# A four-stage graph network on one core: the repeated-source test of the first loop moves from the vector engine to the matrix product, and its counting work is regrouped

## The chip, the cores and the metric

The kernel runs on one core of a Trainium2 chip, as one launch. The metric is the device time of an execution in microseconds. A core has five engines that run their own instruction streams and meet only at semaphores: PE (matrix products, with its weight loads listed as PEld), DVE (vector), ACT (scalar), POOL (GpSimd) and SP (which only issues transfers). Each stream runs in its written order, so an instruction that waits holds up everything behind it on its engine.

## The reference

Four graph layers run over 3125 nodes with 128 features and 53125 edges, sorted by destination. Only the first one and a count table are touched here:

```python
# x <- relu(layernorm(x)) feeds each layer (pre-norm)
def _L0_gnn_ref(x, rows, cols, vals, W, b):
    gathered = vals[:, None] * x[cols]
    neighbor = jax.ops.segment_sum(gathered, rows, num_segments=N)
    combined = jnp.concatenate([x, neighbor], axis=1)
    out = combined @ W.T + b
    norm = jnp.sqrt(jnp.sum(out * out, axis=1, keepdims=True))
    return out / jnp.maximum(norm, EPS)
```

In the kernel the rows are gathered by destination and added at the source. The layers that follow (a message network with a segment maximum, two attention layers, two mean layers) come after the loop in question. They use the count table K, which holds how many edges run between each pair of nodes, and which the same first loop builds.

## The kernel before

**The first loop** ("the round loop") has 44 rounds. A round does two independent things at once.

*Ten steps of the scatter.* A step takes 128 edges. `pick(s)` on PE (L1245) multiplies a one-hot of the destinations, `dst_hot`, with the window of node rows in `HN`, which gives a row for each edge. ACT copies that with the edge weight as scale into `picked` (L577). `add_up(s)` on PE (L1256) multiplies `src_row`, the matrix that says which edges of the step have the same source, with `picked`: each edge's row now holds the sum over all edges with its source. ACT copies the result to `rows` (L586). POOL then issues an indirect transfer (L501) that adds the 128 rows to a table `sum_d[t]` in HBM at the rows named by `index`. There are five tables, one for each step of a half, t = s % 5. An indirect transfer may not name a row twice. So an edge that has an earlier edge with its source in the same step is sent to a spare row above N. DVE finds these: `earlier_ones(s)` (L832) multiplies `src_row` with a triangular matrix and accumulates along the row into `again`. `indices(half)` (L838, L843) turns five such columns into indices. `destinations` (L817) and `sources` (L823) make the one-hots of five steps at a time.

*Thirteen counts.* `count_hots(j)` on DVE makes two one-hots in f16 for 128 edges: `khot` with 500 columns (L850) and `slohot` with 125 (L851). PE multiplies them (L1263), ACT copies the product to `cnt` (L594), and `add_counts(j)` on DVE (L859) adds it into a window of `K`. Before the second count DVE reads 13 window numbers from SBUF into registers (`windows_of`, L807), and PE reads 10 (L1267).

**What sets the order** is the order written out in the code. All engines go over slots j = 0..12: count j, then `pick(j-2)`, then `add_up(j-3)`. `add_counts(j-2)` follows the hots of j, and the last two adds of a round stand at its end. `rows` has five slots, so a row of step s is written only when the transfer of step s-5 has landed. SP reloads `dst_hot` and `src_row` of a half (L312, L313) when the sums that read them are done and the indices of that half were made.

**After the loop** SP writes parts of K away (`step_aside`), waits until the five tables have landed, and reads them back. PE goes on at L1212, when a part of K is out.

## Time and profile before

| | us |
|---|---|
| median of 3 runs | 3449.99 (3446.93 to 3453.83) |
| the profiled execution | 3453.56 |
| its span, first to last instruction | 3451.8 |
| first indirect transfer of the loop issued | 140.60 |
| last one issued | 1139.77 |
| stages after the loop | from about 1142 to the end |

The profiled execution is 3.6 us above the median. The loop takes some 29% of the span. A row of a grouped view names line, engine, operation and tiles, then the busy time and the mean of one, then the idle time of the engine just ahead of these instructions with what released it. A row of the timeline begins with the start time and the duration. "issue" is time in which the engine waited for nothing that the profile shows.

### The profile page before, as it was taken

To read this page: it belongs to the slowest core of one execution; us is meant where nothing else is said; L and a number is where in the kernel's file an instruction comes from. 1 tells how busy PE (TensorE), PEld (TensorE's weight loads), DVE (VectorE), ACT (ScalarE), POOL (GpSimd) and SP (SyncE) were. 2 spreads that over 40 slices of the span, in tenths; PEclk is the share of its full clock that TensorE was granted. 3 is DMA by queue.
4 is the path that set the end of the run, shared out by engine and by line. 5 is a ranking of instruction groups with operands and counts; after the bars stand their busy time and mean duration, and the time that the engine had idled before them with its cause. 6 is when DMAs were issued, how large, how long until landed. Compare 5 with 4: busy or idle time off the path is not lost.

```text
span 3451.8 us, 57757 instructions
## 1 busy us (share of the span) xinstructions
PE 1981.8 (57%) x11848; PEld 1603.5 (46%) x11849; DVE 2446.8 (71%) x5674; ACT 1427.9 (41%) x3083; POOL 1313.7 (38%) x1102
## 2 busy tenths in 40 slices
PE   0355565555555138888888730587068611882978
PEld 0233444434443126666666620476057511772867
DVE  7777777777777245666666569699979777997333
ACT  0355555555555113333333320587068611882111
POOL 5267766676666106667767300111011100110000
PEclk9977777677666568999999965799579855996989
DMA  6145445554445934454555260001000200003001
GB/s 169 32 83 91 88 83 84 87 90 84 86 81 90 180 88 127 135 135 137 135 134 137 73 158 0 24 25 26 0 27 23 46 0 15 23 15 60 0 1 37
DMA packets 231553, 251.40 MB, mean 73 GB/s; under 512 B 24850, under 2 KB 167318, under 8 KB 230004
## 3 DMA queue, kind: packets, MB, share of 16 engines
q1 hardware_dynamic: 136756, 183.00, 19.5%
q0 software_dynamic: 78688, 59.77, 12.9%
q10 hardware_dynamic: 16060, 8.00, 0.9%
q8 instruction: 27, 0.44, 0.1%
q14 instruction: 22, 0.18, 0.0%
HBM read 189.53 MB, written 61.15 MB: 73 GB/s over the span
## 4 chain that ended last, share of the span: by engine, by line
issue 18%; DVE 15%; PE 13%; POOL 7%; DMA 5%; ACT 2%; DVEq 1%; POOLq 0%; SPq 0%; ACTq 0%; PEldq 0%
POOL U L476 7%; PE PS L1407 5%; DVE U L1050 5%; DVE U L1057 4%; DMA U<-p_d,index 4%; PE PS L1378 3%; PE PS L1293 1%; DVE U L1028 1%; PE PS L1221 1%; ACT U L679 1%; PE PS L1362 1%; DVE U L1070 1%; PE PS L1302 0%; PE PS L1212 0%; PE PS L1294 0%
## 5 line engine op out<-in xcount | busy, mean ns | idle before, releaser
L501 POOL DMA_INDIRECT sum_d<-U,index x440 | 700.8, 1593 | 354.4 <-ACT U L586 207.6
L1378 PE MATMUL PS<-U 125*125 (+1 forms) x3750 | 513.5, 290 | 149.8 <-POOL U L527 77.0
L1378 PEld LDWEIGHTS PS<-U 125*125 125x125 f32 x3750 | 458.4, 196 | 205.1 <-issue 171.0
L1263 PE MATMUL PS<-wts,U 128*125 128x500 f16 x572 | 308.6, 540 | 355.6 <-DVE U L851 349.9
L476 POOL DMA_INDIRECT U<-p_d,index x440 | 426.2, 969 | 192.1 <-issue 101.0
L594 ACT ACTIVATE U<-PS 125x500 f16<-125x500 f32 x572 | 337.2, 590 | 390.4 <-PE PS L1263 370.4
L527 POOL TENSOR_TENSOR U<-U,K 125x625 f32<-125x625 f32 x75 | 116.2, 1549 | 856.9 <-ACT U L682 478.1
L1050 DVE SCALAR_TENSOR_TENSOR U<-U 125x625 f32<-125x625 f32 x375 | 388.6, 1051 | 44.0 <-PE PS L1378 24.7
L679 ACT ACTIVATE U<-U 125x625 f32<-125x625 f32 x375 | 302.2, 806 | 77.8 <-DVE U L1050 77.7
L850 DVE TENSOR_SCALAR wts<-keys,U 128x500 f16<-128x500 f16 x572 | 242.3, 424 | 112.6 <-issue 112.1
L859 DVE TENSOR_TENSOR K<-K,U 125x500 f16 x572 | 235.5, 412 | 121.5 <-ACT U L594 117.4
L1263 PEld LDWEIGHTS PS<-wts,U 128*125 128x125 f16 x572 | 94.0, 164 | 466.2 <-DVE U L851 360.8
L682 ACT ACTIVATE U<-U 125x625 f32<-125x625 f32 x375 | 272.0, 725 | 11.9
L1256 PE MATMUL PS<-wts,U 128*128 128x128 f32 x880 | 215.2, 333 | 95.3 <-ACT wts L577 95.3
L1028 DVE SCALAR_TENSOR_TENSOR U<-K,U 125x1600 f32<-125x1600 f32 (+1 forms) x150 | 263.4, 1838 | 0.0
L1057 DVE TENSOR_TENSOR U<-U,K 125x625 f32<-125x625 f32 x300 | 240.2, 802 | 10.7 <-ACT U L682 10.7
L538 ACT ACTIVATE U<-PS 128x625 f32<-128x625 f32 (+5 forms) x91 | 44.2, 577 | 470.4 <-PE PS L1364 374.2
L1293 PE MATMUL PS<-ident,U 128*128 128x128 f32 x880 | 194.0, 302 | 78.0 <-DMA U<-p_d,index 69.5
L632 ACT ACTIVATE K<-PS,bcol 128x512 f32<-128x512 f32 x110 | 75.6, 687 | 392.8 <-PE PS L1294 392.8
L1407 PE MATMUL PS<-U,K 125*125 125x257 f16 (+1 forms) x1250 | 188.4, 312 | 82.8 <-DVE U L1132 58.6
L1245 PE MATMUL PS<-U 125*128 x880 | 228.7, 351 | 0.0
L1256 PEld LDWEIGHTS PS<-wts,U 128*128 128x128 f32 x880 | 167.7, 237 | 113.3 <-ACT wts L577 109.8
(190 smaller groups left out, 3588.3 us busy)
## 6 DMA issues: line engine op xcount, KB each, us to landing
U<-dl_d SPq DMA_DIRECT2D x88, 320.0 KB, 3.7
U<-src_d SPq DMA_DIRECT2D x88, 320.0 KB, 4.5
K<-dl_d SPq DMA_DIRECT2D x110, 256.0 KB
K<-pen_d SPq DMA_DIRECT2D x110, 256.0 KB
U<-rows_d SPq DMA_DIRECT2D x15, 625.0 KB, 3.9
sum_d<-U,index POOLq DMA_INDIRECT x440, 3.4
U<-p_d,index POOLq DMA_INDIRECT x440, 3.0
k_d<-K SPq DMA_DIRECT2D x5, 1400.0 KB
```

The source lines that it names most:

```text
L476: pool.indirect_dma_start(dst, None, rows, bass.IndirectOffsetOnAxis(ap=index, axis=0)).then_inc(sem, 16)
L501: pool.indirect_dma_start(sum_d[t], bass.IndirectOffsetOnAxis(ap=index[:, n:n + 1], axis=0), rows[:, t, :], None, compute_op=ALU.add).then ...
L594: nc.scalar.activation(cnt[0:P, j % 3, :], PS[0:P, 4 + j % 2, 0:W * Q], ACT.Copy)\
L679: nc.scalar.activation(zs[0:P, c, :], zs[0:P, c, :], ACT.Relu, bias=cols[0:P, 10, bass.ds(b, 1)])\
L682: nc.scalar.activation(zs[0:P, c, :], zs[0:P, c, :], ACT.Exp, scale=-1.0).then_inc(sig("exp_ready"), 1)
L1028: v_.scalar_tensor_tensor(macc_att[0:P, d0:d1], K[0:P, bass.ds(b, 1), d0:d1].rearrange("p a d -> p (a d)"), cols[0:P, 2, bass.ds(b, 1)], m ...
L1050: v_.scalar_tensor_tensor(zs[0:P, i, :], AB[g % 2][0:P, 0, :], cols[0:P, 9, bass.ds(q * GROUP + i, 1)], AB[g % 2][0:P, 1, :], ALU.add, ALU ...
L1057: v_.tensor_tensor(zs[0:P, i, :], zs[0:P, i, :], K[0:P, bass.ds(q * GROUP + i, 1), g * GC:(g + 1) * GC].rearrange("p a d -> p (a d)"), ALU ...
L1256: mmul(PS[:, 6 + s % 2, 0:D], src_row[half][:, t * EDGES:(t + 1) * EDGES], picked[:, s % 2, :], start=True, stop=True).then_inc(sig("summe ...
L1263: mmul(PS[0:P, 4 + j % 2, 0:W * Q], slohot[:, j % 2, 0:P], khot[:, j % 2, :], start=True, stop=True)\
L1378: last = mmul(PS[0:P, 3 + w, 0:D + 1], zs[0:P, i, w * P:(w + 1) * P], rows, start=first, stop=False, skip_group_check=True)
L1407: last = mmul(PS[0:P, 3 + w, 0:size], K[0:P, b, bass.ds(g * GC + w * P, P)], hs[0:P, b, 0:size], start=b == 0, stop=b == W - 1)
```

## The change

- **Repeated sources.** The triangular matrix and `earlier_ones` go. `picked` gets a 129th column with the constants 3^(63-e), one for each edge e of the step. `add_up` sums it along with the features, so column 128 of `rows` is the sum of 3^(63-e) over the edges with that source. It is over 2.1 x 3^(63-p) for edge p exactly if an earlier one has its source. `indices` compares the five columns of a half at once. It now reads what PE and ACT made, so it waits for `rows_ready`.
- **Ten row slots.** `rows` has ten slots: step s waits for the transfer of step s-10.
- **lo one-hots in two batches.** `slohot` is made by `lo_hots` for 7 and for 6 counts at once.
- **Order.** PE and ACT go over the ten steps: `pick(s)`, one or two counts, `add_up(s)`, with `SLOT_COUNTS = (2,1,1,1,2,1,1,1,2,1)`. The window reads stand at the head of a round. On DVE the adds lag two counts over the end of a round, the indices of half 0 stand at step 6, those of half 1 at step 1 of the next round. The first round is written out ahead of the loop.
- **Smaller ones.** SP no longer waits for `index_ready`. A third slot of `khot` and a third PSUM bank serve count 12. `SRC` is converted in one piece after the loop, and the prologue turns 12 blocks where it turned 16.

```diff
-        rows = take(TABLES, D)
-        slohot = take(2, 128, dt=f16)
-        cnt = take(3, W * Q, dt=f16)
+        rows = take(GCN_STEPS, D + 1)
+        cnt = take(4, W * Q, dt=f16)
...
-                    sp.wait_ge(sig("index_ready"), r * 2 + half)
...
-                    act.wait_ge(tabled[s % TABLES], r * 32 + 16 * (s // TABLES + 2))
-                    nc.scalar.activation(rows[:, s % TABLES, :], PS[:, 6 + s % 2, 0:D], ACT.Copy)\
+                    act.wait_ge(tabled[s % TABLES], r * 32 + 16 * (s // TABLES + 1))
+                    nc.scalar.activation(rows[:, s, :], PS[:, 6 + s % 2, 0:D + 1], ACT.Copy)\
                         .then_inc(sig("rows_ready"), 1)
...
+                j = 0
+                for s in range(GCN_STEPS):
+                    picked_copy(s)
+                    for _ in range(SLOT_COUNTS[s]):
+                        count_copy(j)
+                        j += 1
+                    row_copy(s)
...
-                def earlier_ones(s):
...
-                    v_.scalar_tensor_tensor(bias[:, 1 + t, :], src_row[half][:, t * EDGES:(t + 1) * EDGES], 1.0, earlier,
-                                            ALU.mult, ALU.mult, accum_out=again[:, t:t + 1]).then_inc(sig("again_made"), 1)
...
+            def indices(r, half):
+
+                dve.wait_ge(sig("rows_ready"), r * GCN_STEPS + ((half + 1) * TABLES + 2))
+                v_.tensor_scalar(again, rows[:, half * TABLES:(half + 1) * TABLES, D], order[:, 1:2], spare,
+                                 ALU.is_gt, ALU.mult).then_inc(sig("spare_made"), 1)
...
+            def lo_hots(r, batch):
+
+                j0, j1 = BATCHES[batch]
+                m = r * CNT_PER_ROUND
+                if not isinstance(r, int):
+                    dve.wait_ge(sig("csum_ready"), m + (j1 - CNT_PER_ROUND + 2))
+                v_.tensor_tensor(slohot[:, batch, 0:j1 - j0, :], keys[:, 0:P].unsqueeze(1).to_broadcast([128, j1 - j0, P]),
+                                 SLO[:, bass.ds(m + j0, j1 - j0)].unsqueeze(2).to_broadcast([128, j1 - j0, P]),
+                                 ALU.is_equal)
...
+                for s in range(GCN_STEPS):
+                    if s == 0:
+                        destinations(r, 0)
+                        sources(r, 0)
+                        lo_hots(r, 0)
+                        cwindow = windows_of(CIK, 0, CNT_PER_ROUND - 2, QW - 1) if first else \
+                            windows_of(CIK, r * CNT_PER_ROUND + (-2), CNT_PER_ROUND, QW - 1)
+                    if s == 1 and not first:
+                        indices(r + (-1), 1)
+                    if s == 3:
+                        destinations(r, 1)
+                        sources(r, 1)
+                    if s == 4:
+                        lo_hots(r, 1)
+                    if s == 6:
+                        indices(r, 0)
+                    for _ in range(SLOT_COUNTS[s]):
+                        count_hots(r, j)
+                        if not first:
+                            add_counts(r, j - 2, cwindow[j])
...
+                for s in range(GCN_STEPS):
+                    pick(s)
+                    for _ in range(SLOT_COUNTS[s]):
+                        count(j)
+                        j += 1
+                    add_up(s)
```

The first place is the head of a round on DVE. Before, it stands from `sources` of half 0 (L823) over the first two `earlier_ones` and the window read to the hots of the second count:

```order
L823 TENSOR_TENSOR U<-U 128x640
L825 ISA
L832 SCALAR_TENSOR_TENSOR bias,rowv<-U,wts 128x128 [waits index_ready,same_ready]
L832 SCALAR_TENSOR_TENSOR bias,rowv<-U,wts 128x128
L807 ISA
L807 TENSOR_LOAD U
L850 ISA [waits csum_ready]
L850 TENSOR_SCALAR wts<-keys,U 128x500
L851 ISA
L851 TENSOR_SCALAR U<-keys,U 128x125
```

Now the same head, with `sources` at L842, the first batch of lo one-hots at L864, the window read at L826, and the first hot and add at L871 and L879:

```order
L836 TENSOR_SCALAR U<-U,pidx 125x640 [waits edges_in0]
L842 ISA
L842 TENSOR_TENSOR U<-U 128x640
L863 ISA
L864 ISA [waits csum_ready]
L864 TENSOR_TENSOR bias<-keys,U 128x875
L826 ISA
L826 TENSOR_LOAD U
L870 REGISTER_ALU
L871 ISA [waits csum_ready]
L871 TENSOR_SCALAR wts<-keys,U 128x500
L879 ISA [waits cnt_added,cnt_copied]
```

The window read still stands ahead of nearly all counts of a round, now ahead of the first one too, and a tensor-by-tensor comparison of 875 columns has come in front of it.

The second place is the middle of a round on PE. Before, a count, the pick of the next step and the sum of this step follow each other:

```order
L1263 MATMUL PS<-wts,U 125x500 [waits cnt_copied,chot_ready]
L1245 ISA [waits picked_copied,dst_hot_ready]
L1245 MATMUL PS<-U 128x128
L1254 REGISTER_ALU [waits same_ready]
L1256 MATMUL PS<-wts,U 128x128 [waits rows_ready,picked_copied]
L1261 REGISTER_ALU
L1263 MATMUL PS<-wts,U 125x500 [waits cnt_copied,chot_ready]
```

Now pick, count and sum are of one step, at L1286, L1305 and L1297:

```order
L1286 ISA [waits picked_copied,dst_hot_ready]
L1286 MATMUL PS<-U 128x128
L1303 REGISTER_ALU
L1305 MATMUL PS<-wts,bias 125x500 [waits cnt_copied,chot_ready]
L1295 REGISTER_ALU [waits same_ready]
L1297 MATMUL PS<-wts,U 128x129 [waits rows_ready,picked_copied]
```

The rows read alike, but the sum at L1256 belonged to the step before the pick above it, and the one at L1297 belongs to the same step, with ACT's copy between them.

The third place is the second half of a round on DVE. Before, the indices of half 1 are made from `again` alone:

```order
L832 SCALAR_TENSOR_TENSOR bias,rowv<-U,wts 128x128
L837 REGISTER_ALU
L838 TENSOR_SCALAR rowv<-rowv 128x5 [waits again_made]
L843 TENSOR_TENSOR index<-rowv,U 128x5 [waits tabled2,tabled3,tabled1,tabled4,tabled0,spare_made]
L859 ISA [waits cnt_added,cnt_copied]
L859 TENSOR_TENSOR K<-K,U 125x25x20
```

Now the indices of half 0 at step 6, at L848 and L854, stand between the add and the hot of two counts:

```order
L879 TENSOR_TENSOR K<-K,U 125x25x20
L847 REGISTER_ALU
L848 TENSOR_SCALAR rowv<-U,rowv 128x5 [waits rows_ready]
L850 ISA
L853 REGISTER_ALU [waits spare_made]
L854 TENSOR_TENSOR index<-rowv,U 128x5 [waits tabled3,tabled2,tabled4,tabled1,tabled0]
L870 REGISTER_ALU
L871 ISA [waits csum_ready]
```

DVE now waits there for ACT's fifth row copy of the half.

## Rows read from the trace of the kernel before

**Rows 1.** Grouped view of POOL in the loop, 131 to 1142 us:
```profile
L501 POOL DMA_INDIRECT sum_d<-U,index x440 | 700.8, 1593 | 354.4 <-ACT U L586 207.6 <-issue 146.7
```
**Rows 2.** Timeline of POOL: start, duration, instruction, idle time before it and releaser
```profile
140.60 1.74 POOL L501 DMA_INDIRECT sum_d<-U,index  x1 [54.44 <-issue]
...
620.97 1.55 POOL L501 DMA_INDIRECT sum_d<-U,index  x1 [4.56 <-ACT U L586]
...
1139.77 1.55 POOL L501 DMA_INDIRECT sum_d<-U,index  x1 [0.30 <-issue]
```
**Rows 3.** The loop, 131 to 1142 us, busy by engine, granted clock, DMA share:
```profile
131.00:1142.00 1011.00, 572.29 (x2332) 408.22 (x2332) 746.77 (x2948) 539.29 (x1452) 700.79 (x440) 0.72 0.50 86
```
**Rows 4.** Grouped view of the loop's DVE instructions, 131 to 1142 us:
```profile
L850 DVE TENSOR_SCALAR wts<-keys,U 128x500 f16<-128x500 f16 x572 | 242.3, 424 | 112.6 <-issue 112.1 <-DVE K L801 0.4
L859 DVE TENSOR_TENSOR K<-K,U 125x500 f16 x572 | 235.5, 412 | 121.5 <-ACT U L594 117.4
...
L851 DVE TENSOR_SCALAR U<-keys,U 128x125 f16<-128x125 f16 x572 | 149.1, 261 | 0.0
...
L832 DVE SCALAR_TENSOR_TENSOR bias<-U,wts 128x128 f32<-128x128 f32 x440 | 113.6, 287 | 3.0
...
L823 DVE TENSOR_TENSOR U<-U 128x640 f32<-128x640 f32 x88 | 71.5, 813 | 0.0
L817 DVE TENSOR_SCALAR U<-U,pidx 125x640 f32<-125x640 f32 x88 | 49.7, 565 | 0.0
L832 DVE DVE_READ_ACCUMULATOR bias<-U,wts 128x1 f32 x440 | 34.7, 79 | 0.0
```
**Rows 5.** Grouped view of the loop's ACT instructions, 131 to 1142 us:
```profile
L594 ACT ACTIVATE U<-PS 125x500 f16<-125x500 f32 x572 | 337.2, 590 | 390.4 <-PE PS L1263 370.4 <-DVE K L859 10.8
...
L577 ACT ACTIVATE wts<-PS,U 128x128 f32<-128x128 f32 x440 | 162.3, 369 | 1.4
L586 ACT ACTIVATE U<-PS 128x128 f32<-128x128 f32 x440 | 123.0, 280 | 94.0 <-DMA sum_d<-U,index 90.5 <-PE PS L1256 2.7
```
**Rows 6.** Timeline, the window read's gap on DVE in two rounds:
```profile
134.38 0.35 DVE L850 TENSOR_SCALAR wts<-keys,U 128x500 f16<-128x500 f16 x1 [1.11 <-issue]
...
614.55 0.35 DVE L850 TENSOR_SCALAR wts<-keys,U 128x500 f16<-128x500 f16 x1 [2.72 <-issue]
```
**Rows 7.** Timeline, hand-overs between PE and ACT:
```profile
607.72 0.37 ACT L577 ACTIVATE wts<-PS,U 128x128 f32<-128x128 f32 x1
...
608.14 0.49 PE L1256 MATMUL PS<-wts,U 128*128 128x128 f32 x2 [2.03 <-ACT wts L577]
...
615.14 0.68 PE L1263 MATMUL PS<-wts,U 128*125 128x500 f16 x1 [4.11 <-DVE U L851]
...
615.94 0.59 ACT L594 ACTIVATE U<-PS 125x500 f16<-125x500 f32 x1 [4.21 <-PE PS L1263]
```
**Rows 8.** Timeline, a sum on PE at either clock:
```profile
603.64 0.39 PE L1256 MATMUL PS<-wts,U 128*128 128x128 f32 x2
...
620.24 0.64 PE L1256 MATMUL PS<-wts,U 128*128 128x128 f32 x2
```
**Rows 9.** Three stretches of a round, columns as in rows 3:
```profile
611.00:613.00 2.00, 0.03 (x1) 0.00 (x0) 0.79 (x5) 0.59 (x1) 1.68 (x1) 0.50 0.94 246
...
619.00:621.00 2.00, 2.00 (x9) 1.92 (x9) 1.97 (x8) 1.93 (x6) 0.03 (x1) 0.50 0.00 0
...
623.00:625.00 2.00, 1.26 (x8) 0.71 (x6) 1.88 (x11) 1.82 (x6) 1.70 (x2) 1.00 0.39 33
```
**Rows 10.** Timeline, a transfer on POOL issued while a comparison runs on DVE:
```profile
177.92 0.81 DVE L823 TENSOR_TENSOR U<-U 128x640 f32<-128x640 f32 x1
178.01 2.13 POOL L501 DMA_INDIRECT sum_d<-U,index  x1 [0.30 <-issue]
```
**Rows 11.** DMA issues of the page: KB each, median us to landing
```profile
U<-src_d SPq DMA_DIRECT2D x88, 320.0 KB, 4.5
```
**Rows 12.** Timeline, PE's first work after the loop:
```profile
1161.08 4.96 PE L1212 MATMUL PS<-ident,U 125*128 125x125 f32 x25 [29.41 <-DMA k_d<-K]
```

More of the change, by code:

```diff
@@ L569, in _ @@
                                                   for i, dst in enumerate((KEY, SLO))])
+            act.wait_ge(sig("consts_in"), 96)
+            for n in range(2):
+                nc.scalar.activation(picked[:, n, D:D + 1], order[:, 0:1], ACT.Copy)
+            act.wait_ge(sig("tables_zero"), BOTH * 3 * TABLES)
             with act.Fori(0, GCN_ROUNDS) as r:
```

161 lines of the change are left out of this document (77 added, 84 removed).

## The prediction

> **What bounds the kernel now.** The change touches only the first loop, so I read in this order: POOL in the grouped view, POOL in the timeline, then the busy shares of the loop, then the waits of the other engines, and last what lies behind the loop.
>
> POOL issues 440 indirect transfers. They take 700.8 us, 1593 ns each, and POOL is idle for 354.4 us ahead of them, 54.4 of it ahead of the first one [rows 1, 2]. From the first issue at 140.60 to the end of the last at 1139.77 + 1.55 = 1141.3 it is 1000.7 us, or 22.7 us a round. Even where nothing holds POOL, 0.30 us lie between two transfers [rows 2]: 439 x 0.30 = 132 us. So of the 354.4 us idle, 354.4 - 54.4 - 132 = 168 us are real waits, mostly one of 4.56 us in a round for ACT's first row copy [rows 2]. POOL's own floor is 700.8 + 132 = 833 us, or 18.9 us a round. That is the most important number here: **no cut on the other engines is worth more than 168 us** at these durations.
>
> No other engine is full: DVE is busy for 746.8 of 1011 us, ACT for 539.3, PE for 572.3 at a mean granted clock of 0.72 [rows 3]. What makes the wait is the way the engines are coupled. ACT may not write a row before the transfer five steps back has landed, and waits 90.5 us for that [rows 5]. Behind ACT stand its count copies, and DVE waits 117.4 us for them at its adds [rows 4]. A DVE that is late starts the next round late, and at its head DVE reads 13 window numbers, with an idle gap of 2.72 us, in one round of four only 1.11 us [rows 6] (the grouped view has 112 us of it [rows 4]). In that gap POOL runs out of rows.
>
> **The change part by part.**
>
> *Ten row slots.* A row of step s now waits for the transfer ten steps back, issued 18.9 us earlier at POOL's best rate. The same wait cost ACT 90.5 us with five slots. Its removal, with the adds that no longer drain the pipe at the end of a round, is what can close POOL's 168 us. POOL would then be next in line, as its own bound.
>
> *DVE.* Removed: 440 products with the triangle and their accumulator reads, 113.6 + 34.7 us, and 572 lo one-hots, 149.1 us [rows 4]. That is 297 us of durations. The durations of the rows shown add up to 897 us where the engine is busy for 747 with two small kinds more, since they overlap, so I count 0.8 of it: 238 us. Added: 88 batches. The nearest row of the same form is the comparison of `sources`, 640 columns in 813 ns, beside a product of 128 columns in 287 ns, which is 1.03 ns a column. So 875 columns take 1.05 us and 750 take 0.93 us. The other end is the add, 500 columns of f16 in 412 ns, 0.82 ns a column, which gives 0.72 and 0.62 us [rows 4]. I take the first, as only that one has a scalar spread over the columns, so 44 x 1.98 = 87 us. DVE ends at 747 - 238 + 87 = 596 us busy, and with 112 us of window reads 708 us, 16.1 us a round. That is below POOL's 18.9. With the cheaper batches it is 15.4.
> The Trainium skill speaks to this ("Vector Engine (DVE) Microarchitecture Reference", section on performance modes): a two-source operation with one element read again and again as a source ran at one element a cycle, though both sources are 2 bytes wide. By that rule the batches get the first price, and the batching as such gains next to nothing. No row here shows such an operation in f16.
>
> *The batches against POOL.* A transfer whose issue falls into a `sources` comparison takes 2.13 us where most take 1.55 [rows 10]. The comparison ends at 178.73 and the transfer 1.41 us later, so the transfer stood still for 0.58 us. Some 18 transfers of the loop are like that. The batches are comparisons of the same kind, and POOL is now always at work. If they fall anywhere, one of 1.05 us meets the start of a transfer with a chance of 1.05 / 1.89 and holds it for half its length: 0.29 us. One of 0.93 us gives 0.23 us. That makes 0.52 x 44 = 23 us on POOL, the bound engine. From below it is 0, if they fall between starts, from above 44 x 1.98 = 87 us, if each holds a transfer for its whole length. I take 20, near the even spread.
> The Trainium skill has this as a lock ("SBUF — State Buffer", section on the two separate sides): GpSimd and a vector operation with two inputs in SBUF share a port pair, and whoever comes first holds it for the whole instruction. By that rule the change puts new long locks in the way of the engine that bounds. The row agrees, and the 20 us are from it; without the rule or the row the sum would be 20 us lower.
>
> *PE and ACT.* ACT's work stays: 13 count copies of 590, 10 of 369 and 10 of 280 ns a round [rows 5]. New is that pick, ACT's copy and sum of one step follow each other with only the counts between. From ACT's copy to the sum it is 0.05 us, and from PE to ACT 0.12 us [rows 7]. A step then takes copy 0.37 + 0.05 + sum 0.39 + 0.12 + row copy 0.28 = 1.21 us at the high clock (2.4 GHz, granted share 1.00) and 1.46 us with a sum of 0.64 us at the low one (1.2 GHz, 0.50) [rows 8, 9]. The other circle, pick, copy, sum, next pick, has at the low clock at most 0.64 + 0.12 + 0.37 + 0.05 + 0.64 = 1.82 us. I take 1.6. A round before starts at the low clock after PE stood idle at its head, and is at the high one some 8 us later [rows 9]. I expect the same again.
> The round of this ring: head on DVE 0.57 + 0.81 + 1.05 + 2.72 = 5.2 us [rows 4, 6], then 2.2 us to the first row copy (two hots, a count of 0.68, a copy of 0.59, the sum and its copy, partly beside each other), nine more steps of 1.21 to 1.6 with 0.6 us for the slots of two counts, and the next head begins some 1.5 us before the last of them. That is 17.4 us all at the high clock, 20.9 all at the low one, 19.1 half and half; one short window read in four takes off 0.4. So 18.7, against POOL's 18.9 + 0.5 = 19.4. The ring has a slack of 0.7 us a round on average, and ten slots smooth the rest. Its share I set at 4 us in all, bounded by 0 and 44 x (20.5 - 19.4) = 48.
>
> *The indices* are the same two small operations a half, but wait for ACT's fifth row. Behind the wait at step 6 stand DVE's hots of count 8, for which PE would wait. PE has step 5 to do meanwhile, 1.2 to 1.6 us, about what the indices and the hots need. Those of half 1 wait for rows long made. If that cover is gone, it costs a few tenths of a us a round, within the 48.
>
> *Smaller ones.* The first transfer comes later, since a batch and the full window read now stand ahead of it: 3 us. SP issues its reloads by the sums alone; they take 4.5 us to land [rows 11], and half 0's are asked for after step 4, some 5 steps ahead of their use, 6 to 8 us, so they are hidden. If they came 1 us late each round the ring would have 19.7. After the loop PE waits for K to be out [rows 12] while the last transfers land beside it. DVE's last two adds have another window read of some 3 us ahead of them, but POOL ends later still, as before. The prologue's shorter turns and the conversion of `SRC`, a single pass, I cost at nothing: the memset of K and the message stage's own start cover them; bare they are under 1 us each.
>
> *The sum.* POOL's stretch: 833 + 20 + 4 = 857 us, started 3 us later, so it ends at 140.6 + 3 + 857 = 1000.6 in place of 1141.3. That is 141 us less. The profiled execution would take 3453.6 - 141 = 3313 us. It lay 3.6 us above the median, so I forecast **3309 us**.
>
> **The rivals.**
> *The ring at PE's low clock bounds.* For it: PE still idles at the head of each round, and steps are more serial, so PE is less dense within them. Against it: the clock came back in every round before. It gives 20.5 to 20.9 us a round, so 44 x 20.7 = 911 us and 3453.6 - 1000.7 + 911 + 3 - 3.6 = 3363 us; with half of it 3335.
> *POOL at its bare rate.* If the batches miss the transfers' starts and most take 1.55 us, POOL needs 440 x 1.85 = 814 us, which gives 3453.6 - 1000.7 + 814 + 3 - 3.6 = 3266 us. The even spread speaks against it.
> *Slower: the serial step.* In the slots of two counts ACT's second count copy of 0.59 us stands ahead of the row copy, and if nothing covers it the step is 2.4 us at the low clock, the others 1.82. Nine steps are then 17.5, the round 5.2 + 2.2 + 17.5 - 1.5 = 23.4 us, which with the late start gives 3450 + 44 x 0.7 + 3 = 3484 us. It decides once nine steps take more than 16.8 us, 1.87 each. Against it: ACT took no more than its own durations wherever it had work queued, and DVE has 3 us a round to spare.
> *It doesn't do what it says.* The waits for landed transfers return in another form (the indices need the same landings), and POOL idles as before: 3450.
>
> **How the numbers follow.** POOL bound with held transfers, 3290 to 3330: 0.52. The ring at the low clock in part or whole, 3330 to 3365: 0.23. POOL at its bare rate, 3262 to 3290: 0.17. Unchanged: 0.03. Slower: 0.05. The range 3268 to 3352 leaves out the slower and the unchanged case, a half of the ring's upper half and the lowest edge, 2 in 10. A measurement of this kernel can tell 0.2% from no change. Faster 0.92, same 0.03, slower 0.05.
>
> **What would show it.** POOL's transfers should stand at gaps of 0.30 us nearly throughout, with a mean duration of 1.6 to 1.65 us and more of those over 1.8 us, and the loop's 440 should span some 857 us. The batches should take 1.05 and 0.93 us. ACT's row copies should wait for no transfer. DVE should show idle time at the indices or at the count copies, 2 to 3 us a round. If POOL still idles for more than 1 us at the head of rounds, the ring bounds, and the granted clock there decides by how much. The prediction is wrong if the window read's gap has grown, if a reload lands late, or if the transfers' mean duration leaves 1.55 to 1.7 us.

## The result: 3.8% faster, close to the forecast

| | us |
|---|---|
| before, median of 4 runs | 3451.39 (3446.93 to 3453.83) |
| after, median of 4 runs | 3319.80 (3319.09 to 3320.99) |
| ratio after to before, 95% interval | 0.9622 (0.9609 to 0.9636) |
| the profiled execution of after | 3319.97, span 3318.2 |
| forecast | 3309, range 3268 to 3352 |

The median of before is that of four runs now; it was 3449.99 of three when the forecast was made. The change takes off 131.6 us, and 133.6 us of the span. I go through the profile in the order of the prediction. First POOL, in the grouped view of the loop, 125 to 1040 us, to be held against [rows 1]:

```profile
L511 POOL DMA_INDIRECT sum_d<-U,index x440 | 736.2, 1673 | 204.6 <-issue 92.2 <-ACT U L601 76.7 <-DMA sum_d<-U,index 30.2
```

The idle time fell from 354.4 to 204.6 us, and the transfers themselves grew from 700.8 to 736.2 us. POOL's timeline shows what kind of idle time is left (start, duration, instruction, idle before it and releaser):

```profile
143.58 1.89 POOL L511 DMA_INDIRECT sum_d<-U,index  x1 [57.48 <-ACT U L601]
...
606.67 1.55 POOL L511 DMA_INDIRECT sum_d<-U,index  x1 [0.30 <-issue]
608.52 2.65 POOL L511 DMA_INDIRECT sum_d<-U,index  x1 [0.30 <-issue]
611.48 1.55 POOL L511 DMA_INDIRECT sum_d<-U,index  x1 [0.30 <-issue]
...
1006.40 1.55 POOL L511 DMA_INDIRECT sum_d<-U,index  x1 [0.30 <-issue]
1012.94 1.54 POOL L511 DMA_INDIRECT sum_d<-U,index  x1 [4.99 <-DMA sum_d<-U,index]
1019.62 1.55 POOL L511 DMA_INDIRECT sum_d<-U,index  x1 [5.13 <-DMA sum_d<-U,index]
1025.36 1.54 POOL L511 DMA_INDIRECT sum_d<-U,index  x1 [4.19 <-issue]
```

57.5 us lie ahead of the first transfer and 439 gaps of 0.30 us, some 132 us, between the others. The last three transfers wait 13.4 us beyond that. Added up transfer by transfer, what is left of the 168 us of real waits is **0.2 us**. POOL works without a break from the first transfer to the last but three.

The whole loop, 125 to 1028 us, columns as in [rows 3]:

```profile
125.00:1028.00 903.00, 613.29 (x2332) 390.38 (x2332) 628.57 (x1586) 549.80 (x1452) 736.18 (x440) 0.74 0.57 101
```

DVE fell from 746.8 to 623.1 us: 5.5 of the 628.6 us are the end of a memset ahead of the loop, which the earlier start of this stretch takes in. PE rose from 572 to 613, and its mean granted clock is 0.74 where it was 0.72. A round starts at the low clock and is at the high one later, as in [rows 9] (same columns):

```profile
603.00:605.00 2.00, 1.26 (x4) 0.56 (x4) 1.44 (x5) 0.53 (x2) 1.70 (x2) 0.50 1.00 270
...
613.00:615.00 2.00, 1.33 (x7) 0.78 (x7) 1.50 (x6) 1.64 (x6) 1.58 (x2) 1.00 0.80 118
```

The other engines, grouped view of the same stretch:

```profile
L864 DVE TENSOR_TENSOR bias<-keys,U 128x875 f16<-128x875 f16 x44 | 46.8, 1064 | 0.0
L864 DVE TENSOR_TENSOR bias<-keys,U 128x750 f16<-128x750 f16 x44 | 41.2, 936 | 0.0
L879 DVE TENSOR_TENSOR K<-K,U 125x500 f16 x572 | 238.4, 417 | 116.1 <-ACT U L609 113.6 <-issue 0.6 <-DVE K L879 0.2
L871 DVE TENSOR_SCALAR wts<-keys,U 128x500 f16<-128x500 f16 x572 | 207.5, 363 | 81.6 <-issue 46.5 <-PE PS L1305 24.8
...
L601 ACT ACTIVATE U<-PS 128x129 f32<-128x129 f32 x440 | 123.2, 280 | 127.1 <-DMA sum_d<-U,index 77.0 <-PE PS L1297 41.1
L1286 PE MATMUL PS<-U 125*128 x880 | 231.2, 354 | 109.7 <-issue 86.7 <-DVE U L836 22.9
```

The two batches cost 1064 and 936 ns. DVE's gap at the window read fell from 112 to 46.5 us. ACT's row copies still wait 77.0 us for landed transfers, and this time it costs nothing: they wait because the ring of PE, ACT and DVE has run ahead and filled POOL's ten slots.

Last, what follows the loop. SP writes K away once DVE's last add is done, and PE waits for that [rows 12] (timeline of after):

```profile
999.14 17.46 SPq L299 DMA_DIRECT2D k_d<-K  x8
...
1028.27 4.96 PE L1253 MATMUL PS<-ident,U 125*128 125x125 f32 x25 [32.37 <-DMA k_d<-K]
```

PE starts 1161.08 - 1028.27 = 132.8 us earlier. The same write-out of before:

```profile
1133.28 17.15 SPq L288 DMA_DIRECT2D k_d<-K  x8
```

That is 134.1 us later than now, while POOL's last transfer ends only 1141.3 - 1026.9 = 114.4 us earlier. So the saving of the span, 133.6 us, goes by K's write-out and not by POOL's end. The kernels of the experiments bear it out: in all of them, from the start of the write-out to the end of the span it is 2311.6 to 2319.3 us (before 2318.5, after 2319.1), while from POOL's end it is anything from 2286 to 2306 us (before 2310.5, after 2291.3).

### The profile page after: what moved, and what is told of

Read it like the earlier page. It is cut to its first block, busy times and chain, and to the rows that moved or that the text cites. A ratio compares the mean times of both kernels' runs of the same rounds, so it can differ in the third digit from the quotient of the medians.

```text
span 3318.2 us, 55733 instructions
## 1 busy us (share of the span) xinstructions
PE 2023.6 (61%) x11844; PEld 1588.7 (48%) x11845; DVE 2325.3 (70%) x4311; ACT 1437.2 (43%) x3081; POOL 1346.9 (41%) x1102
## 3 DMA queue, kind: packets, MB, share of 16 engines
q0 software_dynamic: 78688, 59.77, 13.2%
## 4 chain that ended last, share of the span: by engine, by line
issue 19%; DVE 15%; PE 14%; POOL 9%; DMA 4%; ACT 2%; DVEq 1%; POOLq 0%; SPq 0%; ACTq 0%; PEldq 0%
POOL U L486 8%; PE PS L1452 6%; DVE U L1091 5%; DVE U L1098 4%; PE PS L1423 4%; DMA U<-p_d,index 3%; ACT U L698 1%; DVE U L1069 1%; PE PS L1262 1%; PE PS L1338 1%; PE PS L1407 1%; DVE U L1111 1%; POOL index L522 0%; DMA U<-o_d 0%; PE PS L1253 0%
## 5 line engine op out<-in xcount | busy, mean ns | idle before, releaser
L511 POOL DMA_INDIRECT sum_d<-U,index x440 | 736.2, 1673 | 204.6 <-issue 92.2
L1297 PE MATMUL PS<-wts,U 128*128 128x129 f32 x880 | 270.7, 399 | 139.5 <-ACT wts L592 124.8
L609 ACT ACTIVATE U<-PS 125x500 f16<-125x500 f32 x572 | 322.3, 586 | 30.0 <-PE PS L1305 28.9
L1297 PEld LDWEIGHTS PS<-wts,U 128*128 128x128 f32 x880 | 174.6, 245 | 310.7 <-ACT wts L592 308.6
L879 DVE TENSOR_TENSOR K<-K,U 125x500 f16 x572 | 238.4, 417 | 116.1 <-ACT U L609 113.6
L1286 PE MATMUL PS<-U 125*128 x880 | 231.2, 354 | 109.7 <-issue 86.7
L1305 PE MATMUL PS<-wts,bias 128*125 128x500 f16 x572 | 272.3, 511 | 25.0 <-DVE wts L871 22.7
L871 DVE TENSOR_SCALAR wts<-keys,U 128x500 f16<-128x500 f16 x572 | 207.5, 363 | 81.6 <-issue 46.5
L549 ACT ACTIVATE U<-PS 128x625 f32<-128x625 f32 (+4 forms) x87 | 43.5, 584 | 472.2 <-PE PS L1409 374.2
L1286 PEld LDWEIGHTS PS<-U 125*128 125x128 f32 x880 | 183.5, 258 | 120.9 <-issue 120.4
L592 ACT ACTIVATE wts<-PS,U 128x128 f32<-128x128 f32 x440 | 162.8, 370 | 180.9 <-PE PS L1286 177.3
```

The lines of the kernel that those rows point to most:

```text
L511: pool.indirect_dma_start(sum_d[t], bass.IndirectOffsetOnAxis(ap=index[:, n:n + 1], axis=0), rows[:, n, 0:D], None, compute_op=ALU.add).th ...
L609: nc.scalar.activation(cnt[0:P, count_slot(j, 3), :], PS[0:P, count_bank(j), 0:W * Q], ACT.Copy)\
L1286: mmul(PS[:, 2 + s % 2, 0:D], dst_hot[half][0:P, t * EDGES:(t + 1) * EDGES], HN[0:P, bass.ds(window[s], 1), :].rearrange("p a d -> p (a d) ...
L1297: mmul(PS[:, 6 + s % 2, 0:D + 1], src_row[half][:, t * EDGES:(t + 1) * EDGES], picked[:, s % 2, :], start=True, stop=True).then_inc(sig("s ...
L1305: mmul(PS[0:P, count_bank(j), 0:W * Q], slohot[:, batch, j - BATCHES[batch][0], :], khot[:, count_slot(j, 2), :], start=True, stop=True)\
```

## The experiments

The theory after the result: POOL bounds the loop, the ten slots brought it there, and the batches hold its transfers. The rivals: the ring still sets the pace, the gain is from a lighter DVE, or the longer transfers have another cause. Each kernel was timed beside the kernel before, whose medians were 3448.5 to 3450.0 us. "After" in an edit means the changed kernel. POOL's line is that of the grouped view of the loop each time, and "real waits" are its idle time beyond 0.30 us, without that ahead of the first and of the last three transfers.

**Were the ten slots needed?** After, with five row slots again:

```diff
-        rows = take(GCN_STEPS, D + 1)
+        rows = take(TABLES, D + 1)
...
-                    act.wait_ge(tabled[s % TABLES], r * 32 + 16 * (s // TABLES + 1))
-                    nc.scalar.activation(rows[:, s, :], PS[:, 6 + s % 2, 0:D + 1], ACT.Copy)\
+                    act.wait_ge(tabled[s % TABLES], r * 32 + 16 * (s // TABLES + 2))
+                    nc.scalar.activation(rows[:, s % TABLES, :], PS[:, 6 + s % 2, 0:D + 1], ACT.Copy)\
```

> The changed kernel with five row slots in place of ten; all else as changed, and the output is complete. Theory A (POOL at its own rate bounds the round, and ten slots keep it fed): the indices of a half now need all five rows of it, so with five slots the rows of a half can only be written as the transfers of the half before land, and POOL stands idle at each half for a landing (3.5 us), a row copy and the indices, 4 to 5 us twice a round. That is 8 to 10 us a round, 3320 + 44 x 9 = 3670 to 3760 us, slower than the kernel before. Theory B (the ring of DVE, PE and ACT sets the round and POOL merely follows): little depends on the slots, at most 2 us a round, below 3410 us.

Measured: 3675.9 us (3674.2 to 3677.3), 1.066 of before (1.064 to 1.067). Grouped view, 125 to 1400 us:

```profile
L511 POOL DMA_INDIRECT sum_d<-U,index x440 | 693.2, 1575 | 590.6 <-DVE index L854 474.5 <-issue 88.4 <-ACT U L601 27.7
...
L601 ACT ACTIVATE U<-PS 128x129 f32<-128x129 f32 x440 | 122.9, 279 | 600.1 <-DMA sum_d<-U,index 598.6 <-PE PS L1297 1.5
```

That is at the lower end of theory A. ACT waits 598.6 us for landings and POOL 474.5 us for indices that need ACT's rows. The new source test closes a circle: the indices of a half need its five rows, and with five slots these need the landed transfers of the half before. With ten slots the circle is cut. So without the slots the rest of the change loses. The other way round, **before, with ten slots and nothing else** (the sources share their bytes to make room):

```diff
-        rows = take(TABLES, D)
+        rows = take(GCN_STEPS, D)
...
-                    act.wait_ge(tabled[s % TABLES], r * 32 + 16 * (s // TABLES + 2))
-                    nc.scalar.activation(rows[:, s % TABLES, :], PS[:, 6 + s % 2, 0:D], ACT.Copy)\
+                    act.wait_ge(tabled[s % TABLES], r * 32 + 16 * (s // TABLES + 1))
+                    nc.scalar.activation(rows[:, s, :], PS[:, 6 + s % 2, 0:D], ACT.Copy)\
```

> The kernel before with ten row slots in place of five and nothing else of the change, but for what makes room for them (sources kept as floats and converted in one pass after the loop, the lo one-hots in another tile). Output complete. ACT's 90 us of waits for landings should go. If the slots alone carry the gain, since POOL is then fed at its own rate: 3290 to 3320 us. If DVE's work and the adds that drain the pipe at the end of a round bound it then, as I expect (DVE is busy for 17 us of a round, reads windows for 2.4 and waits through the drain): 21 to 21.5 us a round, 3365 to 3400 us.

Measured: 3360.3 us (3359.5 to 3360.8), 0.974 (0.973 to 0.976), with

```profile
L501 POOL DMA_INDIRECT sum_d<-U,index x440 | 694.3, 1578 | 272.0 <-issue 150.0 <-ACT U L587 115.6 <-DMA sum_d<-U,index 6.4
...
L587 ACT ACTIVATE U<-PS 128x128 f32<-128x128 f32 x440 | 123.9, 282 | 0.0
```

The wait of 90.5 us [rows 5] is gone, POOL's real waits are halved to 84 us, and two thirds of the change's gain, 89 us, are there, slightly more than the expected 49 to 84.

**Is POOL the bound?** If it is, time taken off DVE gains nothing. After, with the window numbers read once ahead of the loop, so that its counts go to other windows of K:

```diff
-                        cwindow = windows_of(CIK, 0, CNT_PER_ROUND - 2, QW - 1) if first else \
-                            windows_of(CIK, r * CNT_PER_ROUND + (-2), CNT_PER_ROUND, QW - 1)
...
+            cwindow = windows_of(CIK, 0, CNT_PER_ROUND, QW - 1)
```

> The changed kernel, with DVE's window numbers read into registers once ahead of the loop instead of in each round, so that counts are added in the wrong windows of K and the attention and mean layers compute on a wrong count table; the amount of work is the same. It takes some 1.5 to 2 us of idle time a round from DVE. Theory A (POOL is full): nothing reaches the end, 3308 to 3325 us, a few us either way by how the batches then fall on the transfers. Theory B (the ring still has a share in the bound): up to 44 x 1.8 = 80 us less, 3240 to 3290 us.

Measured: 3312.2 us (3310.8 to 3314.7), within theory A. All that the read cost DVE is worth 7.6 us, and POOL's line is nearly that of after:

```profile
L511 POOL DMA_INDIRECT sum_d<-U,index x440 | 733.1, 1666 | 205.3 <-issue 95.9 <-ACT U L601 76.7 <-DMA sum_d<-U,index 30.2
```

The same on the ten-slot version of before, where POOL still idled at the head of a round:

```diff
+            cwindow = windows_of(CIK, 0, CNT_PER_ROUND, QW - 1)
...
-                    if j == 0:
-                        cwindow = windows_of(CIK, r * CNT_PER_ROUND, CNT_PER_ROUND, QW - 1)
```

> The kernel before with ten row slots (3360 us, with 84 us of real waits left on POOL), and DVE's window numbers read once ahead of the loop, so that counts are added in the wrong windows of K; the amount of work is the same. If the head of the round on DVE is what leaves POOL without rows there, the 84 us go: the read takes 2.8 us in three rounds of four and 1 us in the fourth, 103 us in all, more than the 84, so POOL is full at 833 us and the time is 3275 to 3290 us. If the drain at the end of a round is the cause instead, POOL's waits stay over 50 us: 3330 to 3360 us.

Measured: 3295.1 us (3292.8 to 3295.5), 65 us less than with the read.

```profile
L501 POOL DMA_INDIRECT sum_d<-U,index x440 | 710.0, 1614 | 195.0 <-issue 157.3 <-DMA sum_d<-U,index 14.3 <-ACT U L587 13.9
```

The real waits fell from 84 to 0.7 us, with the drain at the end of a round still in place. So **without the read at the head, POOL no longer starves**, as the prediction had it. Whether any other work of that size taken off DVE would have done the same was not tried. But the transfers got longer by 16 us in sum: once POOL hardly idles, more of its starts fall into DVE's work.

**What do the batches cost?** After, with the lo one-hots made one per count again:

```diff
+                b, i = (0, j) if j < 7 else (1, j - 7)
+                v_.tensor_scalar(khot[:, count_slot(j, 2), :], keys[:, :], KEY[:, bass.ds(m, 1)], None, ALU.is_equal)
+                v_.tensor_scalar(slohot[:, b, i, :], keys[:, 0:P], SLO[:, bass.ds(m, 1)], None, ALU.is_equal)\
...
-                        lo_hots(r, 0)
...
-                    if s == 4:
-                        lo_hots(r, 1)
```

> The changed kernel with the lo one-hots made one per count again, by the operation with a column of scalars, in place of the 88 batches; all else as changed, output complete. DVE's work is about equal: 88 batches of 1.06 and 0.94 us against 572 short ones that take some 0.16 us each beside their neighbours. Theory A (POOL bounds, and long comparisons on DVE hold up its transfers): the mean of a transfer falls from 1673 ns to 1600 to 1620 ns, those of 2.65 us vanish, and the time falls by 440 x 0.06 = 25 us, 3290 to 3302 us. Theory B (the ring bounds): within 10 us of 3320. If DVE was nearer to its limit than thought, it is slower, up to 3350.

Measured: **3284.4 us** (3282.1 to 3287.6), 0.952 (0.951 to 0.953). It is the best version of this study, 35.4 us ahead of after and 4.8% ahead of before, and a little better than expected.

```profile
L511 POOL DMA_INDIRECT sum_d<-U,index x440 | 703.2, 1598 | 202.6 <-issue 95.4 <-DVE index L854 67.5 <-ACT U L601 26.0
```

The transfers are 33.0 us shorter in sum, the idle time hardly moves. DVE is busy for 662 us in the loop in place of 623 and the kernel is faster. Is it the batch's length on DVE or its two operands in SBUF? After, with the ramp operand of the batches copied to PSUM once:

```diff
-                v_.tensor_tensor(slohot[:, batch, 0:j1 - j0, :], keys[:, 0:P].unsqueeze(1).to_broadcast([128, j1 - j0, P]),
+                v_.tensor_tensor(slohot[:, batch, 0:j1 - j0, :], PS[:, 1, 0:P].unsqueeze(1).to_broadcast([128, j1 - j0, P]),
```

> The changed kernel with the batches of lo one-hots as they are, but their first operand, the ramp 0 to 124, is read from a PSUM bank that nothing else uses, where it is written once ahead of the loop. Output complete. The run with single lo one-hots came to 3284 us and brought the mean of a transfer from 1673 to 1598 ns. Theory A (a DVE operation with both inputs in SBUF holds a port that POOL's transfer needs at its start): with one input in PSUM the hold is gone though DVE works as long as before, so the mean falls to 1600 ns and the time to 3283 to 3297 us. Theory B (what hurts is a lump of 1 us on DVE that delays hots, indices and so the feed of POOL): nothing changes, 3313 to 3327 us.

Measured: 3297.7 us (3292.7 to 3303.2), 22 us less than after. The median is 0.7 us above the range of the operands' theory and far from the other; the mean of a transfer came to 1623 ns, not to 1600.

```profile
L864 DVE TENSOR_TENSOR bias<-PS,U 128x875 f16<-128x875 f32 x44 | 46.8, 1063 | 0.0
L864 DVE TENSOR_TENSOR bias<-PS,U 128x750 f16<-128x750 f32 x44 | 41.0, 932 | 0.0
...
L511 POOL DMA_INDIRECT sum_d<-U,index x440 | 714.1, 1623 | 204.9 <-issue 101.1 <-ACT U L601 72.5 <-DMA sum_d<-U,index 23.8
```

The batches take as long as ever, and the transfers are 50 ns shorter, 22.1 us in sum, about the whole gain. The transfers of 2.3 us and more, 20 in after, are all gone; of 1.8 to 2.3 us there are 29, where after has 16. So **for the batches it is the place of the operands that holds POOL, not how long DVE is busy.** How such a hold looks is seen in after, with the two engines side by side:

```profile
608.50 0.41 DVE L879 TENSOR_TENSOR K<-K,U 125x500 f16 x1
608.52 2.65 POOL L511 DMA_INDIRECT sum_d<-U,index  x1 [0.30 <-issue]
608.83 0.93 DVE L864 TENSOR_TENSOR bias<-keys,U 128x750 f16<-128x750 f16 x1
```

The batch ends at 609.76 and the transfer 1.41 us later, at 611.17. That is the 1.41 us of [rows 10]. The transfer stood still for 2.65 - 1.55 = 1.10 us, more than the batch's own 0.93, so the add ahead of the batch, with two operands in SBUF too, held it as well. The prediction knew only one hold for each transfer. The same two operations in this run, with the batch's operand in PSUM:

```profile
210.75 0.41 DVE L879 TENSOR_TENSOR K<-K,U 125x500 f16 x1
210.78 1.80 POOL L511 DMA_INDIRECT sum_d<-U,index  x1 [0.30 <-issue]
211.08 0.94 DVE L864 TENSOR_TENSOR bias<-PS,U 128x750 f16<-128x750 f32 x1
```

The transfer ends at 212.58, which is 1.42 us after the add's end at 211.16. The batch runs beside it until 212.02 and doesn't hold it.

The 1.41 us make it possible to say what held each long transfer. In after, 170 of the 192 transfers of over 1.62 us end 1.41 us (within 0.03) after some DVE operation ends; with 1.31 us in place of 1.41 it would be 3. The number of these transfers by that operation:

| DVE operation that ends 1.41 us before | after | ramp in PSUM | ramp and sources in PSUM | single lo one-hots | single, sources in PSUM |
|---|---|---|---|---|---|
| the batches | 25 | 0 | 0 | - | - |
| `sources` | 46 | 34 | 0 | 24 | 0 |
| the adds | 86 | 83 | 74 | 27 | 27 |
| `destinations`, one input | 7 | 9 | 6 | 46 | 47 |
| the 500-column hots, one input | 6 | 14 | 16 | 38 | 44 |

(The third and the fifth of these kernels follow below.) In all four cases, an operation that gets one of its two operands from PSUM has no long transfer behind it any more. Of the 29 transfers of 1.8 to 2.3 us here, 17 stand behind an add and 8 behind `sources`, which both still have two operands in SBUF. The last two rows point to operations with a single input in SBUF that hold transfers too, so two inputs would not be the whole condition; no run tested that. The Trainium skill's lock ("SBUF — State Buffer", section on the two separate sides) names two inputs in SBUF, against a GpSimd operation that reads SBUF, and besides that operations in a two-port mode. It doesn't say whether an indirect transfer counts as such a read, and no trace shows the mode; for the operations with two inputs these runs agree with it, if the transfer counts.

After, with each batch made twice:

```diff
+                for again_ in range(2):
+                    ins = v_.tensor_tensor(slohot[:, batch, 0:j1 - j0, :], keys[:, 0:P].unsqueeze(1).to_broadcast([128, j1 - j0, P]),
```

> The changed kernel with each batch of lo one-hots made twice in a row, output complete. It adds 1.06 + 0.94 us to DVE's round. Theory A (holds on POOL's port, POOL bound): each second batch holds a transfer as often and as long as the first did, which by the difference to the single ones is some 35 us for all, so 3345 to 3365 us, with a mean of 1740 to 1760 ns for a transfer and more of over 2.6 us. Theory C (DVE has no slack left): the 2 us reach the end whole, 3320 + 88 = 3400 to 3415 us.

Measured: 3352.0 us (3348.4 to 3353.2), 32 us more than after, the time that the holding theory gave, but not by its way:

```profile
L511 POOL DMA_INDIRECT sum_d<-U,index x440 | 735.7, 1672 | 231.1 <-issue 105.8 <-DVE index L854 66.8 <-ACT U L601 42.6
```

The mean is 1672 ns where 1740 or more were expected, and instead POOL has real waits of 28.6 us. DVE is some 90 us busier, the ring has no slack left, and POOL idles. The match of the time was luck, and the run says nothing for the theory of holds; it says that the ring was within 2 us a round of bounding.

Two more runs tried to take away further holds. First the kernel with the ramp in PSUM, now with the sources' float operand in a PSUM bank too (count 12 shares another count's bank):

```diff
-                v_.tensor_tensor(same, same, SRCF[:, bass.ds(r * GCN_STEPS + half * TABLES, TABLES)].unsqueeze(2)
+                v_.tensor_tensor(same, same, PS[:, 1, bass.ds(r * GCN_STEPS + half * TABLES, TABLES)].unsqueeze(2)
```

> The changed kernel with the batches, the ramp in one PSUM bank and the float sources in another, so that neither long comparison has both inputs in SBUF; count 12 shares the bank of counts 0, 2 and so on and count 0 waits for its copy. Output complete. The ramp alone gave 3298 us and 1624 ns a transfer, of which 29 still took 1.8 to 2.3 us. Theory A (holds by operands): those go, 1595 to 1605 ns, 3283 to 3290 us, level with the single one-hots. Without a hold by sources: 3295 to 3300 us.

Measured: 3292.2 us (3289.0 to 3293.5), between the two expectations. The mean of a transfer is 1608 ns. There are none of 2.3 us and more, but 36 of 1.8 to 2.3 us. No transfer stands behind a `sources` comparison any more, and 30 of the 36 stand behind an add. Then the same line on the version with single lo one-hots:

> The changed kernel with the lo one-hots made one per count again, and the float sources that the comparison of 640 columns reads kept in a PSUM bank, so that no long DVE operation with two inputs in SBUF is left. Output complete. Theory A: of the 1598 ns a transfer took with single lo one-hots, the 88 comparisons of sources hold some 25 to 30, so 1570 ns, 440 x 0.028 = 12 us less than 3284: 3268 to 3278 us, unless something else is due by then. Theory B (no hold by operands): 3280 to 3288 us, or a little more as an operand from PSUM may make the comparison longer.

Measured: 3284.9 us (3283.3 to 3286.4), no gain over its 3284.4.

```profile
L511 POOL DMA_INDIRECT sum_d<-U,index x440 | 698.7, 1588 | 201.6 <-issue 90.7 <-DVE index L854 70.2 <-ACT U L601 24.5
```

POOL's transfers are 4.5 us shorter in the profile, and the median is not lower; the spread of either kernel's runs is 3 to 5 us and can hide that. The expectation of 12 us missed: by the 1.41 us, the 24 transfers behind `sources` were 5.1 us too long in sum, and they are gone. What is left stands mostly behind `destinations`, the hots and the adds (118 of 124). Nothing was run against those holds.

**What were the other parts worth?** After, with the adds of a round drained at its end, as before:

```diff
-                        if not first:
-                            add_counts(r, j - 2, cwindow[j])
-                        elif j > 1:
+                        if j > 1:
...
+                for n in range(2):
+                    add_counts(r, CNT_PER_ROUND - 2 + n, cwindow[CNT_PER_ROUND - 2 + n])
```

> The changed kernel, but the last two adds of a round stand at the round's end again and no longer lag into the next one. DVE then waits at the end of each round for ACT's copy of count 12, 1.5 to 2 us. Theory A (POOL bounds, the ring has slack): 0 to 1 us a round reaches the end, 3320 to 3360 us, and POOL's idle time grows by that. Theory B (the ring bounds): the whole 1.5 to 2 us a round, 3385 to 3410 us.

Measured: 3312.3 us (3310.8 to 3314.0), 7.5 us *faster* than after, below either expectation.

```profile
L511 POOL DMA_INDIRECT sum_d<-U,index x440 | 703.3, 1598 | 230.0 <-issue 99.3 <-ACT U L601 75.8 <-DVE index L854 36.6
```

POOL has real waits of 27.5 us again, mostly 1.4 us at a time for the indices behind the window read, and its transfers are 33 us shorter. With its starts shifted by that, only 1 transfer ends 1.41 us after a batch, where 25 did. The lag of the adds took away 27 us of waits and brought 33 us of holds.

After, with the product with the triangle back in place of the weighted column's comparison (ten slots, the order and the batches stay; four of its five results a half go to a PSUM bank):

```diff
-                dve.wait_ge(sig("rows_ready"), r * GCN_STEPS + ((half + 1) * TABLES + 2))
-                v_.tensor_scalar(again, rows[:, half * TABLES:(half + 1) * TABLES, D], order[:, 1:2], spare,
+                dve.wait_ge(sig("again_made"), r * GCN_STEPS + (half + 1) * TABLES)
+                v_.tensor_scalar(again, again, 0.0, spare,
...
+                    for t in {2: (0, 1), 3: (2,), 4: (3,), 5: (4,), 7: (5, 6), 8: (7, 8), 9: (9,)}.get(s, ()):
+                        earlier_ones(r, t)
```

> The changed kernel with the product with the triangle and its accumulator reads back on DVE (ten a round, one or two a step), and the indices made from them; PE's 129th column is still computed and not read. Output complete. It adds 10 x (0.29 + 0.08) us to DVE's round less overlaps, some 3 us. Theory A with DVE's slack of 2 to 3 us used up: DVE becomes the bound, 20.5 to 21.5 us a round against some 19.7, so 3355 to 3400 us, and POOL idles again. If DVE has more slack than that: 3320 to 3335 us, and then the repeated-source change was not needed once the rest was made.

Measured: 3310.7 us (3308.7 to 3311.8), 9 us faster than after, where both expectations had it slower or equal.

```profile
L514 POOL DMA_INDIRECT sum_d<-U,index x440 | 727.6, 1654 | 206.6 <-issue 105.3 <-DVE index L857 64.5 <-DMA sum_d<-U,index 18.6
```

440 products more on DVE, which is busy for 698 us in place of 623, and POOL's real waits are 1.3 us. DVE had room for them all. The transfers are 8.6 us shorter with other chance meetings: 79 of 1.8 to 2.3 us, none of 2.3 us or more. So the change's title part, the new test for repeated sources, gained nothing in this order.

**What are the 0.30 us between two transfers?** With POOL as the bound they are 132 us. The version with single lo one-hots, with the wait for the indices once a half and the wait for the row dropped, which the indices imply:

```diff
-                        pool.wait_ge(sig("rows_ready"), k + 3)
+                        if t == 0:
+                            pool.wait_ge(sig("index_ready"), r * 2 + (half + 2))
...
-                        pool.wait_ge(sig("index_ready"), r * 2 + (half + 2))
```

> The changed kernel with single lo one-hots, and POOL waits for the indices only once a half and no longer for the rows, which the indices wait for themselves; before each transfer it waits for the landing in that table alone. Output complete. It asks whether the 0.30 us between two transfers is the price of the three waits. If it is, two waits and their register arithmetic less take 0.1 to 0.2 us, 440 x 0.15 = 66 us at full POOL, bounded by DVE's 0.9 of the round: 3240 to 3265 us. If the 0.30 us belong to the transfer instruction itself: 3280 to 3288 us.

Measured: 3285.0 us (3281.7 to 3285.6), no gain. Its timeline:

```profile
600.04 1.55 POOL L511 DMA_INDIRECT sum_d<-U,index  x1 [0.30 <-issue]
601.89 1.55 POOL L511 DMA_INDIRECT sum_d<-U,index  x1 [0.30 <-issue]
```

The 0.30 us are there with one wait ahead of a transfer (two ahead of the first of a half) as with three. They belong to the transfer, or to something that these runs don't touch.

## Why the prediction was right, and where its steps were off

**The bound was right.** "No cut on the other engines is worth more than 168 us": of the 168, all but 0.2 went, and then POOL set the pace: taking the window read off DVE gained 7.6 us in all, and shorter transfers gained 35 though DVE had more work. That ten slots are what opens the way is shown from both sides, by 89 us gained alone and 356 us lost without them.

**The whole, worked out from the runs:**

| from | to | us |
|---|---|---|
| before, 3449.1 | ten slots alone, 3360.3 | -88.8 |
| ten slots alone, 3360.3 | all of the change but the batches, 3284.4 | -75.9 |
| all but the batches, 3284.4 | after, 3319.8 | +35.4 |

The kernel before was 3448.5 to 3451.4 us beside the different kernels, so a row is good to some 3 us. The middle row is the 84 us of waits at the head of the rounds, closed by the new order, less some longer transfers. Which of the order, the lag and the lighter DVE closes them is not settled: undoing the lag brought 27.5 us of waits back and undoing the lighter DVE 1.3, and neither cost time, but beside the batches, whose holds change with every shift. No run has both undone, or either without the batches.

**The hold on the transfers was mis-sized.** This is the term that failed: 20 us forecast, from 1.05 / 1.89 and half a length, and the transfers grew by 736.2 - 700.8 = 35.4 us. By the 1.41 us, the 25 transfers behind a batch were 23.8 us too long in sum, close to the forecast, but not in its way. The starts were not spread evenly: 23 of the 25 are at the batch of 750 columns, and 20 of them started 0.30 us ahead of it, in an add, and stood still for 1.1 us. That this sum came near was luck. The missing part is mostly one that the prediction put at nothing: a POOL that never idles meets more of the other operations, above all the adds, behind which the transfers were 4.8 us too long before and 13.2 us now (in the version of before with ten slots, taking the read out cost 16 us more in the transfers without any batch). The mean of 1673 ns lies above the 1.6 to 1.65 us that were to be seen. The bounds of 0 and 87 us held. The slack term, 4 us forecast, measured 0.2.

**The end of the sum was in the wrong place.** I let the saving end with POOL's last transfer. What follows the loop hangs on DVE's last add and K's write-out. POOL's stretch came to 883 us, 26 over the forecast, but 13.4 of that are the last three transfers, which wait while K is written out, beside PE's own wait, and cost nothing. The other 13 are the hold less the slack (15.4 - 3.8 = 11.6) and gaps a little over 0.30 us. Against them stands that DVE now ends further ahead of POOL: with ten slots in front of POOL it is 14.4 us (without the 13.4), where it was 1141.3 - 1133.3 = 8.0. So 141 - 13 + 6.4 = 134.4 us, and measured are 134.1. Two errors partly cancelled. The last 3.4 us of the miss of 10.8 are the distance of the profiled execution from the median: 3.6 us before and 0.2 after, and I took off the whole.

**DVE's prices were right.** 1.05 and 0.93 us forecast, 1.064 and 0.936 measured. The 875 columns of 2 bytes take 247 ns more than the 640 columns of 4 bytes of `sources` (817 ns here), 1.05 ns a column, so the smaller type gained nothing. The Trainium skill's one element a cycle for such a source ("Vector Engine (DVE) Microarchitecture Reference", section on performance modes) agrees with that. DVE's busy time was not right: 623 us, forecast 596. With 88 us added by the batches, 212 us went and not 238.

**The window read was overrated.** I added it behind the batch, 112 us in all. Its gap is 46.5 us, as the read seems to run beside the batch. In three rounds of four the first hot starts 2.5 us after the batch's start, with an idle gap in front of it of only 1.47 us (timeline of after):

```profile
601.03 1.07 DVE L864 TENSOR_TENSOR bias<-keys,U 128x875 f16<-128x875 f16 x1
...
603.56 0.43 DVE L871 TENSOR_SCALAR wts<-keys,U 128x500 f16<-128x500 f16 x1 [1.47 <-issue]
```

In the fourth round there is no gap at all; before, it was 0.85 us there, and the 1.11 us of [rows 6] were the first round's. Without the longer gap the ring should need less than the 18.7 us a round that I gave it, and it ran ahead of a POOL at 19.8; how fast it would run alone, no run shows.

**"ACT's row copies should wait for no transfer" was wrong.** They wait 77.0 us: a ring faster than POOL must end waiting for POOL somewhere, and here its slots are that place. A wait for the bound engine is a sign that it is the bound.

**Others.** The first transfer came 3.0 us later, as said. DVE idles 113.6 us for ACT's count copies, 2.6 us a round, as said, but this sign told nothing, for it was 117.4 us before. PE's clock came back in each round, as said, so the rival of the low clock fell. The slower rival, the serial step, didn't come: real waits are 0.2 us. The rival of POOL at its bare rate of 1.55 us didn't come either; single lo one-hots come nearer to it, with 1598 ns and 3284 us.

## What to carry to other kernels

Before speeding up what feeds an engine, work out that engine's own floor, durations plus the gaps that remain when nothing holds it: it caps the gain, and once it is reached, buffers in front of it, not cuts elsewhere, got it there. From then on count every edit on the other engines by what it does to this one: here 13 short one-input operations beat two long ones with two operands in SBUF by 35 us, though they cost DVE more. And let the sum end at the event that the next stage waits for, not at the last instruction of the busiest engine.

## What was not expected of the hardware

- A held transfer ends 1.41 us after the DVE operation that held it, and that tells which one it was. Two operations in a row can hold one start: 2.65 us in place of 1.55, for 20 transfers of after, from an add into the 750-column batch. It isn't so each time: the transfer at 600.77 ends 1.42 us after `sources` (1.77 us long), though the 875-column batch follows at once. What decides that is open.
- The batch with one operand in PSUM, in f32, costs DVE the same, 1063 ns to 1064 and 932 to 936, and frees POOL of 22 us. Operations with a single input in SBUF seem to hold transfers as well: in the version with single lo one-hots, 46 long ones end 1.41 us after `destinations` and 38 after a 500-column hot.
- A read of 13 numbers to registers left a shorter gap behind a longer DVE operation, 1.47 us where it was 2.72, as if it ran beside it. Its gap was long in three rounds of four and short in the fourth, before and after; what decides that was not tried.
- The 0.30 us between two indirect transfers stay when two of three semaphore waits are dropped.
- The last three transfers of the loop wait 4.99, 5.13 and 4.19 us while K's write-out runs, which here lies beside a longer wait. That the write-out is the cause was not tried.
